# A float32 output projection in an attention layer, in place of split halves

**Trace summary.** The page is one execution under the profiler, slowest core; times in us unless marked ns, Lnnn a source line. Parts: engine busy times, 40 slices in busy tenths (PEclk is TensorE's granted clock), DMA queues, the critical chain, the costliest instruction groups (busy, mean ns, idle before and its releaser), DMA issues.

```text
span 1724.8 us, 32985 instructions
## 1 busy us (share of the span) xinstructions
PE 1581.2 (92%) x13264; PEld 1018.6 (59%) x13264; DVE 1211.1 (70%) x2544; ACT 932.3 (54%) x1378; POOL 234.4 (14%) x296
## 2 busy tenths in 40 slices
PE   1579999899999999999999999999999999999998
PEld 0334576556765566655765557654666556765666
DVE  6776875857867676767758587676776777686743
ACT  2315655366544765456553665537654566536664
POOL 3021112011020112001030110201111010301100
PEclk9668999999999999999999999999999999999999
DMA  4221002010020001010020100201001100200000
GB/s 128 97 55 38 1 1 65 1 48 1 1 65 29 20 1 46 20 48 1 2 65 1 47 2 1 65 1 47 1 22 45 47 2 2 64 2 11 1 10 10
DMA packets 25102, 48.19 MB, mean 28 GB/s; under 512 B 7411, under 2 KB 16819, under 8 KB 23573
## 3 DMA queue, kind: packets, MB, share of 16 engines
q1 hardware_dynamic: 15840, 28.63, 6.1%
q0 software_dynamic: 6144, 9.45, 2.3%
q10 hardware_dynamic: 2966, 8.01, 1.3%
HBM read 20.70 MB, written 6.29 MB: 16 GB/s over the span
## 4 chain that ended last, share of the span: by engine, by line
PE 64%; DVE 25%; ACT 5%; issue 3%; DMA 1%; POOL 1%; SPq 0%; DVEq 0%; ACTq 0%
PE ps L429 20%; PE ps L707 16%; PE ps L654 8%; DVE mx L1157 7%; PE ps L464 5%; PE ps L588 4%; DVE acc L1313 3%; DVE room L1329 3%; PE ps L508 2%; DVE u L1027 2%; PE ps L436 1%; DVE norm_stats L998 1%; PE ps L495 1%; ACT room L870 1%; DVE gn_st L1040 1%
## 5 line engine op out<-in xcount | busy, mean ns | idle before, releaser
L870 ACT ACTIVATE room<-ps,b_sb 128x512 f32<-128x512 f32 x384 | 263.2, 686 | 461.9 <-PE ps L429 460.7
L707 PE MATMUL ps<-wout_h,room 128*128 128x192 f16 x3072 | 462.4, 247 | 5.4 <-DVE acc L1313 5.4
L1329 DVE SCALAR_TENSOR_TENSOR room<-room 128x512 f16<-128x512 f32 x384 | 263.6, 690 | 177.8 <-ACT room L876 172.8
L707 PE MATMUL ps<-wout_l,room 128*128 128x192 f16 x1536 | 379.4, 247 | 0.0
L707 PEld LDWEIGHTS ps<-wout_h,room 128*128 128x128 f16 x3072 | 287.8, 98 | 46.0 <-DVE acc L1313 11.8
L848 ACT ACTIVATE room<-ps 128x1024 f32<-128x1024 f32 (+3 forms) x288 | 225.4, 809 | 143.1 <-PE ps L468 90.8
L1157 DVE TENSOR_REDUCE mx<-ps 128x2 f32<-128x1024 f32 (+3 forms) x288 | 266.3, 953 | 40.4 <-PE ps L592 19.9
L876 ACT ACTIVATE room<-room 128x512 f16<-128x512 f32 x384 | 241.9, 630 | 34.3 <-PE ps L707 0.7
L654 PE MATMUL ps<-room,v 128*64 128x512 f32 (+3 forms) x1152 | 232.6, 488 | 0.0
L588 PE MATMUL ps<-qk 96*128 96x512 f16 (+3 forms) x576 | 160.6, 352 | 37.6 <-DVE mx L1157 28.2
L464 PE MATMUL ps<-qk 98*64 98x512 f16 (+3 forms) x1152 | 157.2, 333 | 11.7 <-DVE mx L1157 7.8
(11 more groups left out here) (210 smaller groups left out, 2382.3 us busy)
## 6 DMA issues: line engine op xcount, KB each, us to landing
xc<-x_ch SPq DMA_DIRECT2D x8, 768.0 KB, 6.0
qk<-qk_all SPq DMA_DIRECT2D x96, 64.0 KB, 2.5
qk<-qk_all POOLq DMA_DIRECT2D x96, 64.0 KB, 2.5
out<-acc ACTq DMA_DIRECT2D x16, 384.0 KB, 2.5
xt<-x_tok SPq DMA_DIRECT2D x7, 768.0 KB, 7.3
qk<-qk_all POOLq DMA_DIRECT2D x96, 32.0 KB, 2.0
qk<-qk_all SPq DMA_DIRECT2D x96, 32.0 KB, 2.3
room<-w_in SPq DMA_DIRECT2D x2, 1024.0 KB, 10.6
```

The source lines that it names most:

```text
L707: mm = pe.matmul(dst, hid[:, s, tok], w[:, n, :], start=(k == 0 and m == 0 and t % 2 == 0), stop=False, skip_group_check=True)
L870: act.activation(h32[:, i % N_H, :], ps[:, H_BANK[i], :], ACT.Gelu, scale=1 / (U_SCALE * W_SCALE), bias=b1_sb[:, n:n + 1])\
L1329: V.scalar_tensor_tensor(out=h_l[:, s, :], in0=h32[:, s, :], scalar=A_SCALE, in1=h_h[:, s, :], op0=ALU.mult, op1=ALU.subtract)\
```

**Starting point.**

| | before |
|---|---|
| timed runs | 1730.26 us |
| profiled execution | 1726.64 us, span 1724.8 us |
| PE busy (matmul) | 1581.2 us, 92% |
| PEld busy (weight load) | 1018.6 us, 59% |
| DVE busy (VectorE) | 1211.1 us, 70% |
| ACT busy (ScalarE) | 932.3 us, 54% |
| POOL busy (GpSimd) | 234.4 us, 14% |
| chain that ended last | PE 64%, DVE 25%, ACT 5%, issue 3% |

**Computes.**

```python
scores = jnp.einsum('bhqd,bhkd->bhqk', q, k) / jnp.sqrt(jnp.asarray(D, x.dtype))
scores = jnp.where(causal, scores, -jnp.inf)
attn = jax.nn.softmax(scores, axis=-1)
out = jnp.einsum('bhqk,bhkd->bhqd', attn, v)
out = out.transpose(0, 2, 1, 3).reshape(b, s, e)
return out @ Wo + bo
```

**Patch.**

`o32` gets its own buffer of one block, the weight's output part goes to `wo32` by one DMA without scaling, and the product takes two float32 matmuls a tile. The copies to `o_h` and `o_l` go, the last chunks leave the split weight, the tail of block 0 is placed earlier, and a new wait keeps block 1 from writing `o32` before block 0's product has read it.

```diff
-TAIL_AT = ({"wo": 20, "residual": 20, "norm": 24, "turn": 27, "high": 28, "low": 28, "scores": 31,
-            "gate": 31, "best": 33},
+TAIL_AT = ({"wo": 18.5, "residual": 18.5, "norm": 22.5, "turn": 25.5, "high": 26.5, "low": 26.5, "scores": 29.5,
+            "gate": 29.5, "best": 31.5},
...
-        wout_h = sb("wout_h", [P, OUT_CHUNKS, C], F16)
-        wout_l = sb("wout_l", [P, OUT_CHUNKS, C], F16)
+        wout_h = sb("wout_h", [P, CHUNKS, C], F16)
+        wout_l = sb("wout_l", [P, CHUNKS, C], F16)
+        wo32 = sb("wo32", [P, 2, C], F32)
...
-        o32 = tmp[:, 0:2 * N].rearrange("p (c n) -> p c n", c=2)
+        o32 = sb("o32", [P, 2, QB], F32)
...
-                pe.wait_ge(o_hi, at(o_hi, img, (b + 1) * PAIRS))
-                pe.wait_ge(o_lo, at(o_lo, img, (b + 1) * PAIRS))
-                A, BB = CHUNKS, CHUNKS + 1
-                for t in range(b * TB, (b + 1) * TB):
+                pe.wait_ge(o_done, at(o_done, img, (b + 1) * PAIRS))
+                for t in range(TB):
+                    dst = ps[:, bank + t // 2, (t % 2) * C:(t % 2 + 1) * C]
                     tok = slice(t * P, (t + 1) * P)
-                    terms = ((o_h[:, 0, tok], wout_h[:, A, :]), (o_h[:, 0, tok], wout_l[:, A, :]),
-                             (o_l[:, 0, tok], wout_h[:, A, :]),
-                             (o_h[0:TAIL + 1, 1, tok], wout_h[0:TAIL + 1, BB, :]),
-                             (o_h[0:TAIL + 1, 1, tok], wout_l[0:TAIL + 1, BB, :]),
-                             (o_l[0:TAIL + 1, 1, tok], wout_h[0:TAIL + 1, BB, :]))
-                    for n, (lhs, rhs) in enumerate(terms):
-                        mm = pe.matmul(ps[:, bank + t % TB // 2, (t % 2) * C:(t % 2 + 1) * C], lhs, rhs,
-                                       start=(n == 0), stop=(n == 5))
+                    pe.matmul(dst, o32[:, 0, tok], wo32[:, 0, :], start=True, stop=False)
+                    mm = pe.matmul(dst, o32[0:TAIL + 1, 1, tok], wo32[0:TAIL + 1, 1, :], start=False, stop=True)
                     if t % 2:
                         mm.then_inc(wo_ps, 1)
...
-            def high_of_output(img, run):
-                b, pair = divmod(run, PAIRS)
-                act.wait_ge(o_done, at(o_done, img, run + 1))
-                rows = slice(2 * D * (pair % 2), 2 * D * (pair % 2) + 2 * D)
-                act.activation(o_h[rows, pair // 2, b * QB:(b + 1) * QB],
-                               o32[rows, pair // 2, b * QB:(b + 1) * QB], ACT.Copy)\
-                   .then_inc(o_hi, 1)
...
-                    nc.gpsimd.tensor_tensor(o_l[where], o32[where], o_h[where], ALU.subtract).then_inc(o_lo, 1)
...
+                        if pair == 0 and (b or later):
+
+                            dve.wait_ge(wo_ps, at(wo_ps, img, b * TB // 2))
```

More of the change, by code:

```diff
@@ L68 @@
 N_P32, N_H = 5, 4
-N_FILLS = 12
-TAIL_AT = ({"wo": 20, "residual": 20, "norm": 24, "turn": 27, "high": 28, "low": 28, "scores": 31,
-            "gate": 31, "best": 33},
+N_FILLS = 11
+TAIL_AT = ({"wo": 18.5, "residual": 18.5, "norm": 22.5, "turn": 25.5, "high": 26.5, "low": 26.5, "scores": 29.5,
+            "gate": 29.5, "best": 31.5},
            {"wo": 4, "residual": 4, "norm": 6, "turn": 9, "high": 9, "low": 9, "scores": 10,
@@ L219, in build @@
         rcp = sb("rcp", [P, QB // D], F32)
-        o_h = sb("o_h", [P, 2, N], F16)
-        o_l = sb("o_l", [P, 2, N], F16)
         gn_st = sb("gn_st", [CC, 2, 2, 6], F32)
@@ L333, in build @@
         o_done = sem("o_done", NB * PAIRS)
-        o_hi = sem("o_hi", NB * PAIRS)
-        o_lo = sem("o_lo", NB * PAIRS)
         tail_step = sem("tail_step", NB * TAIL_STEPS)
@@ L361, in build @@
                   for c0 in range(0, IN_COLS, W)]
-        FLAT = OUT_CHUNKS * C
+        FLAT = CHUNKS * C
         pieces += [("out", c0, min(W, FLAT - c0)) for c0 in range(0, FLAT, W)]
-        n_small, n_rows, n_late = 2, 3, 3
+        n_small, n_rows, n_late = 2, 3, 4
         wout_h_flat = wout_h[:, :, :].rearrange("p k c -> p (k c)")
@@ L756, in front @@
                 if later:
-                    act.wait_ge(o_lo, at(o_lo, img, 0))
+                    act.wait_ge(o_done, at(o_done, img, 0))
                 tx = tmp[0:CC, 0:2 * N].rearrange("p (c n) -> p c n", c=2)
@@ L819, in tail @@
                 when, bank = TAIL_AT[b], 2 + 2 * b
-                if b == 1:
-                    yield 1
-                    high_of_output(img, NB * PAIRS - 1)
                 yield when["high"]
@@ L835, in attend @@
                 aside = Aside(tail(img, 0))
-                ends = run_ends()
-                run = 0
                 for j, (b, pair, kc) in enumerate(E_ITEMS):
@@ L853, in attend @@
                         rows_of_maxima(img, 1, 3)
-                    if run < len(ends) and j == ends[run] + 6:
-                        high_of_output(img, run)
-                        run += 1
                     aside.until(j)
                 aside.finish()
-                assert run == len(ends) - 1
             def experts(img, following):
@@ L889, in _ @@
             act.dma_start(xt[:, :, :], x_tok[0]).then_inc(x_tok_in, 16)
-            for dst, src in ((b1_sb[:, :], b1), (b2_st[:, :], b2), (gb_sb[:, :, :], gate_b)):
+            for dst, src in ((b1_sb[:, :], b1), (b2_st[:, :], b2), (gb_sb[:, :, :], gate_b),
+                             (wo32[:, :, :], w_out[:, CHUNKS * C:].rearrange("p (k c) -> p k c", k=2))):
                 act.dma_start(dst, src).then_inc(late_in, 16)
@@ L917, in _ @@
                      (rcp[:, :], 1.0),                     (xs[CC:CC + 1, :, :], 1.0),
-                     (k4[3 * D:3 * D + 2, :, :], M_SCALE), (o_h[TAIL:TAIL + 1, 1, :], A_SCALE),
-                     (o_l[TAIL:TAIL + 1, 1, :], 0.0), (b2_sb[:, :], 0.0),
+                     (k4[3 * D:3 * D + 2, :, :], M_SCALE), (o32[TAIL:TAIL + 1, 1, :], A_SCALE),
+                     (b2_sb[:, :], 0.0),
                      (b2_ones[:, :], 0.0), (wc[CC:CC + 1, :, :], 0.0), (b2_ones[0:2, :], A_SCALE))
@@ L968, in power_of_tail @@
                       .then_inc(pow2_done, 1)
[L970 to L974, removed]
+                power_of_tail(0)
+                pool.wait_ge(pow2_done, at(pow2_done, img, 1))
                 power_of_tail(1)
@@ L1189, in tail @@
                         in0=ps[:, bank + i, 0:2 * C].rearrange("p (t c) -> p t c", t=2),
-                        scalar=1 / (A_SCALE * W_SCALE), in1=t1[:, n:n + 2, :],
+                        scalar=1 / A_SCALE, in1=t1[:, n:n + 2, :],
                         op0=ALU.mult, op1=ALU.add).then_inc(tail_step, 1)
@@ L1283, in normalize @@
                         dve.wait_ge(rden_ready, at(rden_ready, img, done + 4))
+                        if pair == 0 and (b or later):
+                            dve.wait_ge(wo_ps, at(wo_ps, img, b * TB // 2))
                         for a in range(2):
                             row, h = 3 * a * D, (2 * pair + a) % 4
-                            ins = V.tensor_tensor(o32[h * D:(h + 1) * D, pair // 2, b * QB:(b + 1) * QB],
+                            ins = V.tensor_tensor(o32[h * D:(h + 1) * D, pair // 2, :],
                                                   ps[row:row + D, bank, :], rden[row:row + D, :], ALU.mult)
```

**Effect.** Run time went down by 1.1%.

The changed kernel took 1714.13 us (median of 5 runs, 1712.22 to 1715.68) against 1731.14 us (1725.88 to 1735.31) for the kernel before, 17.0 us faster by the medians; the recorded ratio is 0.9888, 95% interval 0.9862 to 0.9915. The profiled execution took 1715.68 us.

What follows compares the result with a forecast made beforehand. TensorE was taken to set the pace where the change acts. The sum 4 (product) - 2.5 (experts' copy) - 1.5 (other copies) - 2 (earlier tail) = -2 us gave near 1728 us; predicted 1727 us, range 1714 to 1741.

Steps and rivals of the forecast that it cites:

- the float32 product: Output product in attention: first block pays about 0.5 us an image, 4 us in all; second block's 0.5 us more hides.
- the earlier tail leaves the transposes' wait mostly unchanged: First block's tail: earlier places move everything by one item; 20.1 us of transposes' waits mostly unchanged, 2 us back counted.
- GpSimd's subtraction was off the path: Subtraction on GpSimd: counted as off the path, no gain; the shorter chain behind it only permits the tail's earlier place.
- The slower alternative, weight loads that show: Float32 matmuls: both passes show weight loads, 16 x 0.137 us a block, about 18 us, 1746 us; slower given 0.13.
- The copy in the experts' start: ScalarE's 0.61 us half copy before the group statistics: without it these come about 0.35 us sooner, 2.5 us back.
- The other five copies: Copies beside a TensorE-bound stage: may return part of the 3.1 us scores waited for ScalarE; 1.5 us counted.

**Why the prediction was wrong.**

The forecast was 1727 us (its sum gave 1728), about 3 us less than before; 17.0 us less were measured. The main cause of the gain is not the float32 product: with the halves kept and the tail of the first block alone moved earlier the kernel took 1712.8 us, and with the float32 product and the tail at its old places 1735.3 us. The gain has two parts. TensorE's clock no longer fell to half for short stretches in the row-maxima stages (about 10 us), and TensorE waited less (7.2 us net of the dearer product). The split is shown by filling TensorE's waits in those stages with useless matmuls in both kernels: the kernel before fell from 1731.1 to 1721.0 us, the changed one only from 1714.1 to 1713.8. The first part varies from run to run: beside the filled kernel, the kernel before took 1739.25 us, 18 us more, and over 49 further runs it went from 1726 to 1741 us as the mean granted clock went from 0.974 to 0.965.

- **The clock was not in the sum.** In the profiled execution before, four images took 1.36 us longer than the others, because the granted clock was 0.50 for a stretch behind two waits of TensorE for VectorE's maxima, of 1.13 and 0.45 us. Take these 5.4 us off its 1726.6 us, and 1721.2 are left, as the filled kernel took. The profile's row of the clock in 40 slices shows nothing of it; stretches of a few microseconds do. The Trainium skill, "TensorE: Matmul & The Clock Gate", section "A second HAM failure mode: psum-queue depth-cycling", tells of another kernel in which frequent short idles between groups of matmuls make the clock swing between its two levels; the trace agrees in that waits this short stood before each fall to 0.50.
- **That the earlier tail leaves the transposes' wait mostly unchanged failed.** It took away all of it in the first block, 8.7 of 20.1 us. With the halves kept and the places alone moved, the attention stage fell from 43.86 to 42.56 us an image: 8 x 1.3 = 10.4 us, where the sum had 2.
- **That GpSimd's subtraction was off the path failed.** The profile shows no wait of TensorE for its result, but it held up VectorE: the normalization before the transposes took 2.10 us beside it and 1.25 without. With the old places, putting the subtraction alone back lengthened the attention stage from 43.68 to 44.61 us. The new places alone also part the two, so the two gains don't add.
- **The float32 product was right.** Predicted 0.5 us an image in the first block and hidden in the second; between the halves and float32 at the new places the attention stage differs by 43.19 - 42.56 = 0.63 us, and the time between stages not at all when the copies are there in both (158.61). The slower alternative, weight loads that show, didn't come: 0.33 us a matmul in the chain, though a load of 128 float32 columns lasts 0.19 us.
- **The copy in the experts' start was right in place and a little small.** Predicted 0.35 us an image, measured 0.5: with ScalarE's copies alone put back the time between attention stages went from 158.10 to 158.61 us.
- **The other five copies were worth nothing,** not the 1.5 us counted: with all copies back, the attention stage took 43.2 us as without. The 3.1 us in which scores waited for ScalarE did fall to 0.4, but by the earlier places: with the tail alone moved it fell just so, and with the copies gone and the tail at its old places it stayed at 3.1.

So the waiting part is -1.3 (places) + 0.63 (product) - 0.5 (copy) = -1.2 us an image, some 9 us in all. The last image takes 0.7 us of it back, where nothing follows in which the longer product could hide, and the filled pair measured 7.2 us. The clock did the rest.

What isn't settled is which images get a low stretch. The changed kernel has the same waits of TensorE in the maxima stages and no low stretch, while 0.5 us more an image, from ScalarE's copies alone, gave twelve of them and 1737.2 us. The waits are needed for the fall, as the filling shows, but they don't suffice. As the change leaves these waits as they were, the clock's part of its gain is luck as far as the runs show.

**What to carry to other kernels.**

Before a sum, look at the granted clock in stretches of a few microseconds behind each wait of TensorE, not on the whole-span row: a change of half a microsecond in a loop's period moved a kernel from 1714 to 1736 us, and by only 3 us when the waits were filled. Compare two versions also with TensorE's waits filled, which here took the clock's share out of the difference. An engine whose result nobody waits for can still hold another one: look at what runs beside it on VectorE when GpSimd works, and price moved work by the order in which the waits then end, not by the wait that was there.

**What was not expected of the hardware.**

- Useless matmuls made a kernel faster. With 14 of 512 columns an image in TensorE's two waits, the kernel before went from 1731.1 to 1721.0 us, since the clock stayed at 1.00 in its maxima stages.
- One stretch at a granted clock of 0.50 lengthened an image by 1.36 us (202.48 to 203.84) or 1.66 us (200.66 to 202.32), two by 3.03 us (201.82 to 204.85).
- A VectorE operation of 0.16 us took 1.09 us beside a GpSimd subtraction of 1.15 us and ended within 0.02 us of it.
